# Products of the normed x in a fused graph layer: seven half products in place of eight for 14 of 16 pairs of weight chunks

## What was changed

The chunks are taken in pairs: a unit is the chunks g and g + 4 of one matrix, so there are 16 units, in the order Q, K, V, S four times. The first two are multiplied as before, in halves of 625 rows. For each later one the product is a 2 x 2 block product (two halves of the rows, two of the inner dimension, two chunks) made of seven half products P1 to P7 in place of eight. These need four sums of quarters of xn, made once (GpSimd adds, ScalarE and VectorE split), and four sums of quarters of the weights for each unit (two by GpSimd in one instruction, two by VectorE). Two accumulators are handed on: ScalarE copies the one of P1 into that on which P6 adds, and this one into that on which P7 and P4 add. The reciprocal of VectorE gives way to a logarithm and an exponential of ScalarE and three operations of VectorE. The scatters are issued seven to a unit while sums of weights are due, the rest behind them. Two of the eight comparisons of keys move behind tiles 1 and 3 of V @ Wo, and the reading of the counts from tiles 21 to 34 to tiles 24 to 35.

```diff
-XSCALE = 1024.0
+XSCALE = 512.0
...
+    HN = N // 2
+    HK = KC // 2
+    NU = 2 * KC
+    PLAIN = 2
+    SCAT = 7
+    NPIECE = [(0, 313), (313, HN)]
-    PIECE_AT = [(g + 1,) if g + 1 < NPC else () for g in range(KC)]
+    CELLS_AT = {1: 0, 4: 1, 5: 2, 9: 3, 12: 4, 13: 5}
+    CELLS_LATE = {1: 6, 3: 7}
...
+        def pair_of(u):
+            return u // 4, u // 4 + KC // 2
...
+        BX, BY, BZ, BW = 4, 0, 2, 6
+        def half_of(b):
+            at_n = b * 512 + 512 - NPIECE[0][1]
+            return ps[:, at_n:at_n + HN]
+        B11, B21, T_1, T_2, T_3, T_4, B22 = 0, 1, 4, 5, 6, 7, 8
+        XS_WAIT = {"P5": 1, "P6": 3, "P7": 3, "P3": 4}
+        PRODUCT = {"P1": (BX, "A11", B11), "P2": (BX, "A12", B21), "P3": (BW, "S4", B22), "P4": (BZ, "A22", T_4),
+                   "P5": (BW, "S1", T_1), "P6": (BY, "S2", T_2), "P7": (BZ, "S3", T_3)}
...
+        ORDER = [(0, "C11"), (0, "C12"), (0, "C21"), (0, "C22"), (1, "C11"), (1, "C22"), (1, "C21"), (1, "C12")]
+        for u in range(PLAIN, NU):
+            ORDER.append((u, "P1"))
+            if u > PLAIN:
+                ORDER += [(u - 1, "P3"), (u - 1, "P4")]
+            ORDER += [(u, "P5"), (u, "P6"), (u, "P2"), (u, "P7")]
+        ORDER += [(NU - 1, "P3"), (NU - 1, "P4")]
...
-        DEG_TILE = 37
-        DEG_ADDS = {33: (1, 2, 3), 34: (4, 5, 6), 35: (7, 8, 9)}
+        DEG_TILE = 38
+        DEG_ADDS = {35: (1, 2, 3), 36: (4, 5, 6), 37: (7, 8, 9)}
...
-        PART_TILE = {i: s for s, i in enumerate((21, 22, 24, 25, 27, 28, 30, 31, 33, 34))}
+        PART_TILE = {i: s for s, i in enumerate((24, 25, 27, 28, 30, 31, 32, 33, 34, 35))}
...
@@ in the program of GpSimd @@
+            pool.wait_ge(xt_free, 5)
+            pool.wait_ge(xs_ok, 3)
+            pool.tensor_tensor(Xf[0][:, :, :], *both(0, 0, 0), ALU.add).then_inc(xf_ok, 1)
...
+            pool.wait_ge(xt_free, NT)
+            pool.tensor_tensor(Xf[1][:, :, :], *both(0, 0, HN), ALU.add)
+            pool.tensor_tensor(Xf[2][:, :, :], *both(0, HK, HN), ALU.add).then_inc(xf_ok, 1)
+            pool.wait_ge(xf_ok, 2)
+            pool.tensor_tensor(Xf[2][:, :, :], Xf[1][:, :, :], Xf[2][:, :, :], ALU.add).then_inc(xf_ok, 1)
+            pool.wait_ge(xf_ok, 3)
+            pool.tensor_tensor(Xf[1][:, :, :], Xf[0][:, :, :], Xf[1][:, :, :], ALU.subtract).then_inc(xf_ok, 1)
+            pool.wait_ge(xf_ok, 4)
+            pool.tensor_tensor(Xf[0][:, :, :], Xf[2][:, :, :], Xf[0][:, :, :], ALU.subtract).then_inc(xf_ok, 1)
+            pool.wait_ge(xs_lo, 2)
+            pool.tensor_tensor(Xf[1][:, :, :], *both(0, HK, 0), ALU.add).then_inc(xf_ok, 1)
+            pool.wait_ge(xf_ok, 6)
+            pool.tensor_tensor(Xf[1][:, :, :], Xf[1][:, :, :], Xf[0][:, :, :], ALU.subtract).then_inc(xf_ok, 1)
+            def tw_sums(u):
+                s0 = at["chunk", u, 0] % NR
+                w = raw[:, s0:s0 + 2, :].rearrange("p a (q n) -> p a q n", q=2)
+                for i in range(2):
+                    landed(pool, at["chunk", u, i])
+                if u > PLAIN:
+                    pool.wait_ge(w_lo, split_at(u - 1, "u"))
+                pool.tensor_tensor(Tw[:, 0:3:2, :], w[:, 1, :, :], w[:, :, 0, :], ALU.subtract).then_inc(pool_tw, 1)
...
+            def scattered_ahead(u):
+                compared = sum(v + (kind(v) == "Q") < u for v in CELLS_AT)
+                return min(SCAT * (u - PLAIN), CPP * compared)
+            tw_sums(PLAIN)
+            for u in range(PLAIN + 1, NU):
+                for c in range(scattered_ahead(u - 1), scattered_ahead(u)):
+                    scatter(c)
+                tw_sums(u)
+            for c in range(scattered_ahead(NU - 1), ET):
+                scatter(c)
...
@@ in the program of ScalarE @@
+            def t_hi(u):
+                act.wait_ge(tw_ok, nth(u))
+                act.wait_ge(xn_done, done(u - 1, "P6") if u > PLAIN else done(0, "C22"))
+                split_hi(two(T_1), Tw[:, 0:2, :], u)
+            def u_hi(u):
+                act.wait_ge(xn_done, done(u - 1, "P4") if u > PLAIN else done(1, "C12"))
+                split_hi(two(T_3), Tw[:, 2:4, :], u)
+            def b22_hi(u):
+                split_hi(whl[:, B22, 0, :, :].rearrange("p k n -> p (k n)"), chunk_of(u, 1)[:, 1, :], u)
...
+            def pass_x(u):
+                act.wait_ge(xn_done, done(u, "P1"))
+                act.wait_ge(y_free, u)
+                if u + 1 < NU:
+                    act.wait_ge(sum_read, u + 2)
+                else:
+                    act.wait_ge(so_ok, WO_ + 1)
+                act.activation(half_of(BY), half_of(BX), ACT.Copy).then_inc(y_set, 1)
...
+            def p5_out(u):
+                act.wait_ge(xn_done, done(u, "P5"))
+                rows_free(u, 1, 1)
+                act.activation(to_of(u)[:, 1, halves_at(1)], half_of(BW), ACT.Copy).then_inc(w_read, 1)
+            def pass_y(u):
+                act.wait_ge(xn_done, done(u, "P6"))
+                act.wait_ge(z_free, u)
+                act.activation(half_of(BZ), half_of(BY), ACT.Copy).then_inc(z_set, 1)
+            def y_out(u):
+                rows_free(u, 1, 0)
+                act.activation(to_of(u)[:, 1, halves_at(0)], half_of(BY), ACT.Copy).then_inc(y_free, 1)
+            def x_out(u):
+                act.wait_ge(xn_done, done(u, "P2"))
+                rows_free(u, 0, 0)
+                out_of(to_of(u)[:, 0, halves_at(0)], half_of(BX), u, 0).then_inc(x_free, 1)
+            def z_out(u):
+                act.wait_ge(xn_done, done(u, "P4"))
+                rows_free(u, 0, 1)
+                out_of(to_of(u)[:, 0, halves_at(1)], half_of(BZ), u, 0).then_inc(z_free, 1)
...
+            def inverse(p, i):
+                act.wait_ge(feat_ok, 6 * p + 4 + i)
+                steps(act.activation(T1[1][:, :], Qs[:, i, :], ACT.Ln, bias=small[:, :], scale=ksum[:, i:i + 1]))
+                act.activation(T1[1][:, :], T1[1][:, :], ACT.Exp, scale=-1.0).then_inc(feat_exp, 1)
...
@@ in the program of TensorE @@
+            def moving(name, k, ap, a, c):
+                if name[0] == "S":
+                    return XS[int(name[1]) - 1][:, k, ap, a:c]
+                h, kh = int(name[1]) - 1, int(name[2]) - 1
+                return xnT[:, kh * HK + k, ap, h * HN + a:h * HN + c]
+            def product(u, name):
+                b, x_op, q = PRODUCT[name]
+                if q in (B11, B21):
+                    q += 2 * (u % 2)
+                if name == "P1":
+                    pe.wait_ge(w_lo, split_at(u, "a"))
+                    pe.wait_ge(x_free, u)
+                elif name == "P5":
+                    pe.wait_ge(w_lo, split_at(u, "t"))
+                    pe.wait_ge(w_free, u)
+                elif name == "P6":
+                    pe.wait_ge(y_set, nth(u))
+                elif name == "P7":
+                    pe.wait_ge(w_lo, split_at(u, "u"))
+                    pe.wait_ge(z_set, nth(u))
+                elif name == "P3":
+                    pe.wait_ge(w_lo, split_at(u, "c"))
+                    pe.wait_ge(w_read, nth(u))
+                elif name == "P4":
+                    pe.wait_ge(z_read, nth(u))
+                if u == PLAIN and name in XS_WAIT:
+                    pe.wait_ge(xs_lo, XS_WAIT[name])
+                first = name in ("P1", "P5")
+                for k in range(HK):
                     for wp, ap in ((0, 0), (0, 1), (1, 0)):
-                        for a, b in NCOLS:
-                            mm = pe.matmul(acc_of(c)[:, a:b], whl[:, i, wp, k, :], xnT[:, k, ap, a:b],
-                                           start=(k == 0 and wp == 0 and ap == 0), stop=(k == KC - 1 and wp == 1))
+                        for a, c in NPIECE:
+                            start = first and k == 0 and wp == 0 and ap == 0
+                            mm = pe.matmul(half_of(b)[:, a:c], whl[:, q, wp, k, :], moving(x_op, k, ap, a, c),
+                                           start=start, stop=(k == HK - 1 and wp == 1), skip_group_check=not first)
                 mm.then_inc(xn_done, 1)
...
-            for c in range(2, 4 * KC):
-                product(c)
...
+            for u in range(PLAIN, NU):
+                product(u, "P1")
+                if u > PLAIN:
+                    product(u - 1, "P3")
+                if u + 1 < NU:
+                    sums(u + 1)
+                else:
+                    sums_wo()
+                if u > PLAIN:
+                    product(u - 1, "P4")
+                for name in ("P5", "P6", "P2", "P7"):
+                    product(u, name)
+            product(NU - 1, "P3")
+            product(NU - 1, "P4")
...
@@ in the program of VectorE @@
+            def t_sums(u):
+                s0 = at["chunk", u, 0] % NR
+                w = raw[:, s0:s0 + 2, :].rearrange("p a (q n) -> p a q n", q=2)
+                dve.wait_ge(pool_tw, nth(u))
+                steps(dve.tensor_tensor(Tw[:, 1, :], w[:, 1, 1, :], Tw[:, 0, :], ALU.subtract))
```

(137 more changed lines are left out.)

649 lines of the change are left out of this document (404 added, 245 removed).

## The computation

```python
xn = layernorm(x)
# products of xn: four weight matrices of 1024 x 1024
q, k, v = xn @ Wq + bq, xn @ Wk + bk, xn @ Wv + bv
s = xn @ W_self0 + b0
Q, K = elu(q) + 1, elu(k) + 1
V = Q * sum_rows(K * v) / (Q * sum_rows(K) + 1e-6)
mix = gelu(V @ Wo + bo)
deg_inv = 1 / max(degree, 1)
h = relu(s + (segment_sum(xn[src], dst) * deg_inv) @ W_neigh0)
gnn = h @ W_self1 + (segment_sum(h[src], dst) * deg_inv) @ W_neigh1 + b1
x = x + gnn + mix
x = x + ffn(layernorm(x))        # 4-bit weights, values rounded to 16 bits
```

## The kernel as it stood

| what | value |
|---|---|
| time, median of 3 runs | 1187.53 us (1187.44 to 1187.9) |
| the profiled execution: span (its own time is not given apart) | 1185.2 us |
| TensorE busy in matmuls | 1149.3 us (97%) |
| TensorE loading weights, beside the matmuls | 619.6 us (52%) |
| VectorE busy | 682.1 us (58%) |
| ScalarE busy | 356.0 us (30%) |
| GpSimd busy | 390.6 us (33%) |
| share of the chain of waits that is TensorE | 93%, of which the products of xn (L991) 32% and the products with halves of weights (L1059) 35% |

### Profiler output for the unedited kernel

The page is one execution under the profiler, slowest core; times in us unless marked ns, Lnnn a source line. Parts: engine busy times, 40 slices in busy tenths (PEclk is TensorE's granted clock), DMA queues, the critical chain, the costliest instruction groups (busy, mean ns, idle before and its releaser), DMA issues.

```text
span 1185.2 us, 15184 instructions
## 1 busy us (share of the span) xinstructions
PE 1149.3 (97%) x6273; PEld 619.6 (52%) x6273; DVE 682.1 (58%) x1241; ACT 356.0 (30%) x446; POOL 390.6 (33%) x224
## 2 busy tenths in 40 slices
PE   4899999999999999999999999999999999989978
PEld 3555555555555554444444555444444445479934
DVE  7866846658485773343437634746563345582663
ACT  5635234243324223322311122313110012252540
POOL 1266776767778774676500000000000000000000
PEclk8999999999999999999999999999999999999989
DMA  9846436253451439633821135323220080000005
GB/s 264 334 95 155 97 59 155 20 137 55 102 112 8 106 73 288 161 55 97 289 62 40 62 118 184 106 75 107 89 85 23 18 160 1 1 1 1 1 15 159
DMA packets 156151, 117.61 MB, mean 99 GB/s; under 512 B 93401, under 2 KB 132569, under 8 KB 155058
## 3 DMA queue, kind: packets, MB, share of 16 engines
q1 hardware_dynamic: 86744, 103.41, 28.0%
q0 software_dynamic: 69024, 13.07, 8.5%
q10 hardware_dynamic: 314, 0.16, 0.0%
HBM read 90.13 MB, written 21.41 MB: 94 GB/s over the span
## 4 chain that ended last, share of the span: by engine, by line
PE 93%; DVE 3%; issue 1%; ACT 1%; DMA 1%; SPq 0%; POOL 0%; POOLq 0%; ACTq 0%
PE ps L1059 35%; PE ps L991 32%; PE ps L1088 7%; PE ps L1122 7%; PE ps L1162 7%; PE ps L1192 3%; PE ps L978 2%; DMA x_all<-in_x_dram 1%; PE ps L1109 1%; DVE stats L1208 1%; PE ps L955 0%; DVE xnT L1262 0%; SPq L441 0%; ACT xs L657 0%; DVE whl L1256 0%
## 5 line engine op out<-in xcount | busy, mean ns | idle before, releaser
L602 POOL DMA_INDIRECT at_scratch<-copies,cell x160 | 343.0, 2144 | 161.7 <-DMA at_scratch<-copies,cell 90.7
L991 PE MATMUL ps<-xnT,whl 128*128 128x512 f16 (+1 forms) x2160 | 381.8, 339 | 0.0
L991 PEld LDWEIGHTS ps<-xnT,whl 128*128 128x128 f16 x2160 | 210.6, 98 | 168.9
L1059 PE MATMUL ps<-hb,hT 128*128 128x512 f16 x960 | 207.7, 379 | 1.3 <-DVE hT L1540 1.3
L1059 PEld LDWEIGHTS ps<-hb,hT 128*128 128x128 f16 x960 | 93.9, 98 | 114.5 <-DVE hT L1540 1.8
L1059 PE MATMUL ps<-hb,VT 128*128 128x512 f16 x480 | 103.9, 379 | 1.5 <-ACT S_b L744 1.5
L1059 PE MATMUL ps<-hb,xnT 128*128 128x512 f16 x480 | 104.2, 379 | 0.0
L583 POOL PARTITION_ALL_REDUCE ag_fw<-am_fw x9 | 3.2, 354 | 303.3 <-DVE am_fw L1422 303.3
L1088 PE MATMUL ps<-AT,P 125*128 125x512 f16 (+1 forms) x480 | 84.9, 339 | 0.0
L1122 PE MATMUL ps<-P,AT 125*128 125x512 f16 x360 | 79.0, 379 | 0.0
L1059 PEld LDWEIGHTS ps<-hb,VT 128*128 128x128 f16 x480 | 46.9, 98 | 58.0 <-ACT S_b L744 1.9
(11 more groups left out here) (233 smaller groups left out, 1211.7 us busy)
## 6 DMA issues: line engine op xcount, KB each, us to landing
raw<-in_L_gnn_W_neigh_dram SPq DMA_DIRECT2D x32, 512.0 KB, 4.5
raw<-in_L_gnn_W_self_dram SPq DMA_DIRECT2D x24, 512.0 KB, 5.2
key_b<-key_scratch SPq DMA_DIRECT2D x8, 1250.0 KB, 6.9
raw<-in_L_mix_Wo_dram SPq DMA_DIRECT2D x16, 512.0 KB, 3.6
parts<-at_scratch POOLq DMA_DIRECT2D x20, 312.5 KB, 4.6
at_scratch<-zeros POOLq DMA_DIRECT2D x6, 1020.0 KB, 17.8
x_all<-in_x_dram SPq DMA_DIRECT2D x9, 512.0 KB
x_acc<-in_x_dram SPq DMA_DIRECT2D x9, 512.0 KB
```

Source lines behind the costliest of these rows:

```text
L602: pool.indirect_dma_start(out=at_scr[c % 2][:, :], out_offset=bass.IndirectOffsetOnAxis(ap=cell[:, c:c + 1], axis=0), in_=copies[:, c:c + ...
L991: mm = pe.matmul(acc_of(c)[:, a:b], whl[:, i, wp, k, :], xnT[:, k, ap, a:b], start=(k == 0 and wp == 0 and ap == 0), stop=(k == KC - 1 and ...
L1059: mm = pe.matmul(half_bank(i), stationary[:, k, ap, t * TP:t * TP + P], hb[:, n % 2, k, wp, :], start=(k == 0 and wp == 0 and ap == 0), st ...
```

## Expected

TensorE was taken to bound the stage of the products of xn. From 1187.5 us, 43.8 came off for dropped half products and 6 (stalls), 4 (start) and 12 (scatters) were added: 1165.7, predicted as 1166 us, range 1149 to 1181.

## Measured

The edit cost 9.6% of the run time.

The changed kernel takes 1301.27 us, median of 4 runs (1301.0 to 1304.56), against 1187.49 us (1187.41 to 1187.9): 9.6% slower, ratio 1.0963 with a 95% interval of 1.0948 to 1.0979. The profiled execution took 1301.5 us, its span is 1299.6 us.

A forecast was written before the change was run, and what follows sets the result against it.

The forecast's parts named there:

- Dropping one half product of eight takes 43.8 us off: Products of xn on TensorE: 14 pairs each drop one of eight half products of 3.13 us, 43.8 us off the path.
- VectorE would be near 80% busy: Stage of the products of xn: splitting 3,584 columns per pair instead of 2,048 raises VectorE from 32 to 38 us of 50.
- From that load, 6 us of stalls: Same stage: VectorE near 80% busy, in order, with accumulator copies TensorE waits for, adds an estimated 6 us of stalls.
- The start costs 4 us: Start of the kernel, where GpSimd forms the sums of xn: 4 us more.
- The scatters end about 160 us after the stage, and cost 12 us: After the stage 69 scatters remain, about 186 us; VectorE wants counts behind tile 24, TensorE stalls; with later counts and degrees 12 us.
- The named way to end slower: VectorE or GpSimd misses the 21.9 us pace, pairs take 24 us, late scatters cost 20: about 1194 us; slower given 0.07.

## Review

### Why the prediction was wrong

It forecast 1166 us (1149 to 1181) and 21 us less than before; measured were 1301.27 us, 114 us more. The main cause is the term for stalls in the stage of seven products, put at 6 us (and 4 at its start). The stage holds 87 us of waits of TensorE and another 34 us of half clock and small gaps behind them: its operands were ready late, because work that was not urgent stood ahead of them in the in-order queues of ScalarE, VectorE and GpSimd.

- **Dropping one half product of eight takes 43.8 us off.** Right within 4 us. A half product takes 3.23 us where nothing waits, against 3.17 (a chunk of 12.7 us by four) before, so 98 of them take 316.5 us where 28 chunks took 356.3: 40 us. With the queues reordered and the scatters, sums of xn and comparisons left out, TensorE waited 17.5 us in the 344.2 us of this stage, and the kernel ran in 1176.24 us; so the seven products can be fed, by engines that have this other work taken away. That this is 11 us less than the 1187.6 us of before shows no gain, as nothing was left out there, and even so a pair took 24.6 us, not 21.9.
- **VectorE would be near 80% busy.** The load was put too low. At the forecast pace 80% is about 250 us for the 14 pairs. With all of VectorE's work in place, but the queues reordered and no scatters and no sums of xn by GpSimd, VectorE was busy for 281.0 us of a stage of 361.6: that is 78%, but of a longer stage, and it would be 89% of the 316.5 us of a stage without waits (an estimate from these two runs). In the changed kernel it was busy for 300.1 us, part of that held up by GpSimd, and the stage was so long that its share was 68%, as before.
- **From that load, 6 us of stalls.** This is the step that failed most. It took a share of busy time for a measure of waits. Before, TensorE had two sets of accumulators and whole chunks of 12.7 us in hand; now a copy or an addition of 0.7 to 0.8 us has to fall between two half products of 3.2 us, in two in-order queues that hold longer work ahead of it. A logarithm and an exponential with two table loads stand ahead of the copy behind P6: 6.2 us three times and 3.5 once. They stand ahead of the squares too: 4.2 to 5.8 us three times. Eight scatters stand ahead of the sums of weights: 9.2 us. Twenty comparisons stand ahead of the additions for P4: 2.5 to 4.8 us three times. The splits of Wo stand ahead of the last such addition: 5.3 us. Waits for VectorE's product of K and v, 9.1 us in four, and 15 us at the start of the stage make up nearly all the rest. With the order of the queues altered alone, and no work taken away, the kernel took 1273.0 us, 28 less. With VectorE's reciprocal put back in place of the logarithm it took 1306.08 us: each takes 7.97 us and stands ahead of something else then. How much of the waits a good order alone could remove, and how much is VectorE's load, these runs do not divide: three of the four savings came with work taken away.
- **The start costs 4 us.** This failed too; it was 14.2 us until the plain pairs ended, and 15 us of the 87 are waits in the first unit behind them. GpSimd's additions of 2,500 columns held VectorE up, operation by operation, for 4.8 to 5.9 us each. Without those additions the plain pairs ended 14.0 us earlier, the longest wait of that first unit was 5.5 us in place of 12.1, and the kernel took 1279.93 us, 21 less. The Trainium skill, "GPSIMD Engine Reference", section "Key points", says that GpSimd shares its memory interfaces with VectorE and contends with instructions that have two inputs in SBUF or run in a two-port mode; here the trace agrees for operations with two inputs (splits that took 5.9 us each in place of 1.28), and shows a hold of an operation on three numbers too, 4.83 us in place of 0.17.
- **The scatters end about 160 us after the stage, and cost 12 us.** They ended 157 us after it, but by luck in part: the forecast left some 58 of 2.7 us each for then, while 49 were left of about 3.3 us each, which waited longer for the transfers and for the late comparisons. That VectorE would want the counts behind tile 24 and TensorE could run some tiles further was right. The cost was 20.0 us. Of TensorE's one wait of 15.0 us there, 11.7 go back to VectorE's first addition of counts, which took 12.47 us beside GpSimd's additions of b1 where 0.80 is usual; the other 5 us of the 20.0 are half clock and the degrees. Without any scatter the kernel took 1256.68 us, 45 less: 17.6 in these tiles and 26.9 in the stage. That this is the price of where they stand and not of the transfers themselves is an argument and no measurement: the kernel before has the same 160, as long each (2.14 us, 2.18 after), and TensorE waited for none of them.
- **The clock.** The prediction had no term for it, though the trace of before has a case: behind a wait of 2.33 us at 44.7 us, twelve matmuls take 4.38 us in place of 2.75. The granted clock was 1.00 all through this stage before; after the waits it reads 0.83 to 0.93 in most stretches of 50 us, and a half product behind a wait takes 4.8 to 6.2 us in place of 3.39 as the trace models it, that is at 1.2 GHz in place of 2.4 for a part of it. Idle time ahead of TensorE thus cost at most 1.4 times itself (87.4 us of waits, up to 34 us behind them).
- **The named way to end slower** (VectorE or GpSimd can't hold the pace, a pair takes 24 us and the late scatters cost 20 us, about 1194 us) had the right direction and a quarter of the size: a pair took 31.3 us (438.0 by 14). Its mechanism, engines too slow for the pace, is not what most of the waits show, as the order of the queues alone gave 28 us back. Its 20 us for the scatters met the measured 20.0 by luck: 11.7 of them are VectorE held up by GpSimd, which it did not name.

The order of the queues, the scatters and the sums of xn are separate causes: with reordered queues, no scatters, no sums of xn and the last addition of the stage ahead of half the splits of Wo the kernel took 1198.42 us, 103 less, where the first three alone sum to 94; without comparisons too, 1176.24 us. What is not settled: how much of this can be had with all work in place. The only run with all work in place that was faster than the changed kernel is the reordered one, still 7.3% slower than before. Whether GpSimd's sums of weights (14 of 2.9 us), which also hold VectorE up, cost more than they save was not tried.

### What to carry to other kernels

When a change makes the engine that bounds a stage depend on the others more often, count the hand-overs and, for each, the longest work that stands ahead of it in its queue, not the busy share: here VectorE at 29 to 40 us of 50 and ScalarE at 23 to 32 went with 87 us of waits of TensorE. Before dividing work of 12 us into pieces of 3 us, put every copy that the next piece waits for ahead of all work that can be late. Long additions or clears of GpSimd should not fall where VectorE has short work on the path: here they held it up for 3.7 to 12.5 us at a time.

### What the runs showed of the hardware

- An operation of VectorE on 128 x 3 numbers takes 0.15 to 0.17 us alone and 4.83 or 5.08 us beside an addition by GpSimd of 4.90 or 5.45 us: it ends when GpSimd's does, within 0.03 us. An addition of float16 counts took 12.47 us in place of 0.80 beside six of GpSimd's. Two clears of 2,500 columns each by GpSimd (2.18 us apiece) held one such operation up for 3.71 us, to their end. Not every operation is held. In the same stretch of the changed kernel's trace, VectorE's read of three sums from an accumulator took its usual 0.16 us at 52.16 us, beside GpSimd's addition. And from 100.58 to 101.49 us five operations on one number in each partition took 0.15 to 0.16 us each beside GpSimd's sum of weights, which ran from 99.00 to 102.56 us and held the sixth, with two inputs, up for 1.16 us. What makes the difference was not tested.
- A logarithm and an exponential in turn cost a table load of 1.28 us each, 2.6 us for a pair whose work is 2.7 us. The Trainium skill, "ScalarE: Activation LUTs", section "Table sets: the hidden batching unit", names a set that holds both functions, with one load for the pair; here the trace differs, as it shows two loads each time, sixteen for eight pairs, at 403.16 and 405.91 us for instance.
- Two matmuls of 313 and 312 columns for each loaded set of weights run at 3.23 us for 24, where the same columns in pieces of 512, 512 and 226 took 3.17 us.
